# Half of v ahead of the position products, h stored early and placed by variant, k kept in SBUF

**Profile.** The page is one execution under the profiler, slowest core; times in us unless marked ns, Lnnn a source line. Parts: engine busy times, 40 slices in busy tenths (PEclk is TensorE's granted clock), DMA queues, the critical chain, the costliest instruction groups (busy, mean ns, idle before and its releaser), DMA issues.

```text
span 372.6 us, 4317 instructions; the slowest of 8 cores (362.2 to 372.6 us)
## 1 busy us (share of the span) xinstructions
PE 326.1 (88%) x1627; PEld 177.2 (48%) x1627; DVE 217.4 (58%) x307; ACT 238.9 (64%) x285; POOL 37.1 (10%) x49
## 2 busy tenths in 40 slices
PE   2878999999899959899899699999879897979980
PEld 1658983544333424334488599434333333323440
DVE  2888424063994809493954960807639392929280
ACT  1185439597598948796215651899849796958720
POOL 7260605000000000000003250000000000000000
PEclk9995558899899989999858655699989999989995
DMA  7245895395958697200001779539695969620011
GB/s 175 47 72 98 202 348 107 34 136 60 131 65 113 76 105 82 26 2 0 1 3 29 110 128 375 117 32 142 71 114 63 119 75 116 76 20 1 2 35 57
DMA packets 17884, 33.20 MB, mean 89 GB/s; under 512 B 3224, under 2 KB 9688, under 8 KB 17600
## 3 DMA queue, kind: packets, MB, share of 16 engines
q1 hardware_dynamic: 15360, 24.15, 46.9%
q0 software_dynamic: 2384, 8.63, 7.2%
q10 hardware_dynamic: 112, 0.07, 0.1%
HBM read 11.09 MB, written 8.13 MB: 52 GB/s over the span
## 4 chain that ended last, share of the span: by engine, by line
PE 56%; DMA 20%; DVE 10%; SPq 7%; ACT 3%; issue 2%; ACTq 0%
PE scores L579 20%; DMA q<-scratch_h 18%; PE acc L590 16%; PE scores L563 5%; DVE q_parts L837 4%; PE scores L572 3%; PE acc L572 3%; DMA qk_bias<-in_L_qk_bias 2%; PE scores L503 2%; SPq L440 2%; PE acc L563 2%; DVE inverses L868 2%; SPq L434 2%; DVE late L878 2%; PE scores L535 1%
## 5 line engine op out<-in xcount | busy, mean ns | idle before, releaser
L734 ACT ACTIVATE probs_ring<-scores 128x1024 f32<-128x1024 f32 x192 | 185.8, 1021 | 47.0 <-PE scores L579 47.0
L579 PE MATMUL scores<-q,k 128*128 128x512 f32 x384 | 121.7, 441 | 17.6 <-DMA q<-scratch_h 17.0
L579 PEld LDWEIGHTS scores<-q,k 128*128 128x128 f32 x384 | 68.7, 199 | 110.1 <-issue 55.5
L590 PE MATMUL acc<-probs_ring,v 128*32 128x512 f32 x768 | 106.8, 629 | 1.2 <-ACT probs_ring L734 1.2
L853 DVE CAST q<-q 112x2048 fp32r<-112x2048 f32 x36 | 41.9, 1220 | 19.4 <-DMA q<-split 9.4
L866 DVE LOAD_MASK_SELECT sums<-acc x28 | 0.2, 9 | 83.1 <-PE acc L590 83.1
L868 DVE RECIPROCAL inverses<-sums 128x512 f32<-128x512 f32 (+1 forms) x14 | 40.5, 2896 | 0.5
L878 DVE TENSOR_TENSOR late<-acc,inverses 32x512 f32<-32x512 f32 (+3 forms) x56 | 34.2, 611 | 1.8
L590 PEld LDWEIGHTS acc<-probs_ring,v 128*32 128x32 f32 x768 | 15.4, 110 | 38.5 <-issue 33.0
L486 POOL CAST q_parts<-q_parts 32x1024 fp32r<-32x1024 f32 x12 | 12.4, 1033 | 149.5 <-ACT q_parts L704 148.6
L563 PE MATMUL scores<-q_parts,tables 96*128 96x192 f32 x96 | 21.2, 399 | 0.0
(11 more groups left out here) (91 smaller groups left out, 220.7 us busy)
## 6 DMA issues: line engine op xcount, KB each, us to landing
q<-split SPq DMA_DIRECT2D x24, 256.0 KB, 7.7
scratch_h<-q POOLq DMA_DIRECT2D x8, 640.0 KB, 11.6
q<-scratch_h SPq DMA_DIRECT2D x40, 128.0 KB
q<-q_parts SPq DMA_DIRECT2D x12, 256.0 KB, 4.7
k<-scratch_k SPq DMA_DIRECT2D x24, 128.0 KB, 8.3
scratch_k<-late POOLq DMA_DIRECT2D x2, 1024.0 KB, 8.3
q<-q_parts SPq DMA_DIRECT2D x12, 128.0 KB, 5.3
k<-late SPq DMA_DIRECT2D x12, 128.0 KB, 4.1
```

The source lines that it names most:

```text
L579: last = nc.tensor.matmul(dst[:, half(n)], t.k[p % 2][:, e, bass.ts(KEY_TILES[s], 128)], t.q[p % 2][:, KEY_TILES[s] % VARIANTS, e, half(n) ...
L590: last = nc.tensor.matmul(t.acc[p % 2][VW * m:VW * (m + 1), :], t.v[:, 2 * p + e, KEY_TILES[s], :], probs[:, e, half(n)], start=(s == 0), ...
L734: nc.scalar.activation(t.probs[n % P_RING][:, e, :], score_buffer(t, m)[:], ACT.Exp, bias=-SHIFT).then_inc(S.exp_done, 1)
```

**Starting point.**

| | us |
|---|---|
| median of 3 runs | 374.08 |
| lowest and highest | 372.88, 374.14 |
| the profiled execution's own time | 374.43 |
| its span, core 5, the slowest | 372.6 |
| busy: TensorE, ScalarE, VectorE, GpSimd | 326.1, 238.9, 217.4, 37.1 |
| chain that ended last: TensorE, DMA, VectorE | 56%, 20%, 10% |

**Computes.**

```python
q, k, v = split(qkv(group_norm(x)))                  # 12 heads of 16 channels, 1024 positions
attn = einsum('bqc,bkc->bqk', q * SCALE, k)
rel_h = einsum('bhwc,hkc->bhwk', r_q, Rh)            # 32 rows of positions a query
rel_w = einsum('bhwc,wkc->bhwk', r_q, Rw)            # 32 columns of positions a query
attn = attn.reshape(..., h, w, h, w) + rel_h[:, :, :, :, None] + rel_w[:, :, :, None, :]
x = x + softmax(attn) @ v @ proj_w + proj_b
```

**Change tried.** The value weights and the tables of positions are split on GpSimd and not on VectorE. Two of the four units of v are multiplied ahead of the position products, in banks of their own, and the last split of k comes after the position products. The exponential's table is asked for right after the normalisation. k is no longer stored in DRAM; every pair reads it from SBUF. Both parts of h are stored as soon as each is there, in a scratch with whole rows of 1024, and are loaded by variant, each with a semaphore of its own; a pair starts with its first variant. v is held as 48 columns a pair, with one column of ones that both heads use. The products that fold the bias move to the end of the opening. In the core of the diff below the order of the q and k products, the waits and the tiles are shown too.

```diff
@@ -100,7 +100,7 @@
 def h_loads(p):
-    return 2 * 2 * (p // 2 + 1)
+    return 2 * ((p + 1) // 2)
...
-def prologue_bank(t, j):
-
-    return t.banks[j % len(t.banks)]
+REL_BANKS = (0, 1, 2, 3, 6, 7)
 def rel_bank(t, u):
-    return prologue_bank(t, QK_UNITS + u)[:, 0:LINES * LINE]
+    return t.banks[REL_BANKS[u % len(REL_BANKS)]][:, 0:LINES * LINE]
 def v_bank(t, u):
-    return prologue_bank(t, QK_UNITS + REL_UNITS + u)[:, 0:2 * C]
+    return t.acc[u % 2][:, 0:2 * C]
...
-        self.k_stored = sem("k_stored")
         self.h_stored = sem("h_stored")
         self.rows = [sem(f"rows{i}") for i in range(2)]
         self.keys = [sem(f"keys{i}") for i in range(2)]
-        self.h_rows = [sem(f"h_rows{i}") for i in range(2)]
-        self.h_lo_row = sem("h_lo_row")
+        self.h_first = sem("h_first")
+        self.h_rows = [[sem(f"h_rows{i}{v}") for v in range(VARIANTS)] for i in range(2)]
...
-        self.lora_b = sb("lora_b", [4, 3, C])
+        self.lora_a = sb("lora_a", [4, 3, C])
+        self.lora_b = sb("lora_b", [2 * (N // 128), 3, C])
+        self.table_rows = sb("table_rows", [QROWS, TABLE])
...
+        self.v = sb("v", [128, PAIRS, KTILES, 3 * HD])
         self.probs_ring = sb("probs_ring", [128, P_RING, 2, N])
         self.sums = sb("sums", [128, BANK])
         self.inverses = sb("inverses", [128, BANK])
@@ -291,7 +290,6 @@
         self.in_range = sb("in_range", [1, 1], I32)
         self.minus1 = sb("minus1", [1, 128])
         self.row_max = sb("row_max", [128, 2, N // 128])
-        self.max_t = sb("max_t", [2 * (N // 128), 128])
...
@@ -381,22 +378,24 @@
     nc.vector.tensor_tensor(t.w_lo[:], t.w[:, :, 0:2 * C], t.w_hi[:].bitcast(F32), ALU.subtract).then_inc(W.w_split, 1)
-def split_value_weights(nc, dve, t, W):
-
-    nc.vector.tensor_copy(t.wv[:, 0], t.w[:, :, 2 * C:3 * C]).then_inc(W.wv_set, 1)
-    dve.wait_ge(W.wv_set, 1)
-    nc.vector.tensor_tensor(t.wv[:, 1], t.w[:, :, 2 * C:3 * C], t.wv[:, 0].bitcast(F32), ALU.subtract).then_inc(W.wv_set, 1)
-
-
-def set_tables(nc, dve, t, W, G):
-
-    dve.wait_ge(W.table_loaded, 16)
-    dve.wait_ge(G.gaps_set, 1)
+def split_value_weights(eng, t, W):
+
+    eng.tensor_copy(t.wv[:, 0], t.w[:, :, 2 * C:3 * C]).then_inc(W.wv_set, 1)
+    eng.wait_ge(W.wv_set, 1)
+    eng.tensor_tensor(t.wv[:, 1], t.w[:, :, 2 * C:3 * C], t.wv[:, 0].bitcast(F32), ALU.subtract).then_inc(W.wv_set, 1)
+
+def set_tables(eng, t, W, G):
+
+    eng.wait_ge(W.table_loaded, 16)
+    eng.wait_ge(G.gaps_set, 1)
     own = t.tables[:, 1:].rearrange("p (n b) -> p n b", b=2)[:, :, 0]
-    nc.vector.tensor_copy(own, t.table_rows).then_inc(W.table_hi, 1)
-    dve.wait_ge(W.table_hi, 1)
+    eng.tensor_copy(own, t.table_rows[:]).then_inc(W.table_hi, 1)
+    eng.wait_ge(W.table_hi, 1)
     low = own[QPART:2 * QPART]
-    nc.vector.tensor_tensor(low, t.table_rows[QPART:2 * QPART], low.bitcast(F32), ALU.subtract).then_inc(W.table_set, 1)
+    eng.tensor_tensor(low, t.table_rows[QPART:2 * QPART], low.bitcast(F32), ALU.subtract).then_inc(W.table_set, 1)
+    eng.wait_ge(W.table_set, 1)
 def table_window(t, is_w, line, b):
@@ -408,14 +407,14 @@
-def place_first_h(eng, t, part, placed):
+def place_first_h(eng, t, S, part):
     rows = t.q[0][MAIN + KROWS * part:MAIN + KROWS * (part + 1)].rearrange("p v e n -> p (v e) n").bitcast(F32)
     for b in range(2):
         for g in range(COLBLOCKS):
             eng.dma_start(rows[:, :, bass.ts(2 * g + b, GRID // 2)], t.h_parts[part][b::2, 0, bass.ts(g, GRID // 2)].bitcast(F32)
-                          ).then_inc(placed, 16)
+                          ).then_inc(S.h_first, 16)
 def sync_layer(nc, sp, t, S, G, scratch, exact):
@@ -426,18 +425,15 @@
         sp.dma_start(t.q[i][Q_LAST:MAIN, 0].bitcast(F32), t.q_parts[2 * QPART:QROWS, p, :].bitcast(F32)).then_inc(S.rows[i], 16)
     def place_k(p, i):
+        slot, first = (0, QPART * p) if p < 2 else (1, QPART * (p - 2))
         for part, at in ((0, 0), (1, HD), (0, Q_LAST)):
-            if p < 2:
-                source = (t.k_hi, t.k_lo)[part][0][QPART * p:QPART * (p + 1), :]
-            else:
-                source = scratch["k"][QPART * (p - 2):QPART * (p - 1), part]
-            sp.dma_start(t.k[i][at:at + HD].bitcast(F32), source).then_inc(S.keys[i], 16)
+            sp.dma_start(t.k[i][at:at + HD].bitcast(F32), (t.k_hi, t.k_lo)[part][slot][first:first + QPART, :]).then_inc(S.keys[i], 16)
     def place_h(p, i):
-        for part in range(2):
-            for b in range(2):
-                rows = t.q[i][MAIN + KROWS * part:MAIN + KROWS * (part + 1)].rearrange("p v e (g b n) -> p (v e g) b n", g=COLBLOCKS, b=2)
-                sp.dma_start(rows[:, :, b].bitcast(F32), scratch["h"][part, p - 1, b]).then_inc(S.h_rows[i], 16)
+        for v in range(VARIANTS):
+            for part in range(2):
...
@@ -455,21 +451,24 @@
     place_k(0, 0)
     place_k(1, 1)
     sp.wait_ge(S.rel_hi, TABLE_UNITS)
-    place_first_h(sp, t, 0, S.h_rows[0])
+    place_first_h(sp, t, S, 0)
+    sp.wait_ge(S.rel_lo, TABLE_UNITS)
+    place_first_h(sp, t, S, 1)
     sp.wait_ge(S.rel_hi, REL_UNITS)
     place_w(0, 0)
+    sp.wait_ge(S.rows[0], 16 * rows_loads(0))
     place_w(1, 1)
-    sp.wait_ge(S.h_rows[0], 16 * h_loads(0))
-    sp.wait_ge(S.h_lo_row, 64)
+    sp.wait_ge(S.h_first, 16 * 8)
     sp.wait_ge(S.h_stored, 64)
     place_h(1, 1)
     for p in range(PAIRS):
         if 1 <= p < PAIRS - 1:
             sp.wait_ge(S.s_done, 2 * KTILES * p)
+            place_w(p + 1, (p + 1) % 2)
...
             place_q(p + 1, (p + 1) % 2)
-            place_w(p + 1, (p + 1) % 2)
-            sp.wait_ge(S.k_stored, 16)
+            if p == 1:
+                sp.wait_ge(S.qk_lo, QK_SPLITS)
             place_k(p + 1, (p + 1) % 2)
             place_h(p + 1, (p + 1) % 2)
         if exact:
@@ -484,14 +483,15 @@
     for p in range(PAIRS):
         pool.wait_ge(S.qk_hi, p + 1)
         nc.gpsimd.tensor_copy(t.q_parts[QPART:2 * QPART, p, :], t.q_parts[0:QPART, p, :].bitcast(F32)).then_inc(S.q_again, 1)
-    pool.wait_ge(S.rel_lo, TABLE_UNITS)
-    place_first_h(pool, t, 1, S.h_lo_row)
-    pool.wait_ge(S.qk_lo, QK_SPLITS)
-    pool.dma_start(scratch["k"], t.late[:, 1:QUADS]).then_inc(S.k_stored, 16)
     for part in range(2):
+        if part == 0:
+            pool.wait_ge(S.rel_hi, TABLE_UNITS)
+        else:
+            pool.wait_ge(S.rel_lo, TABLE_UNITS)
         for b in range(2):
-            dst = scratch["h"][part, :, b].rearrange("u k n -> k u n")
-            pool.dma_start(dst, t.h_parts[part][b::2, 1:PAIRS].bitcast(F32)).then_inc(S.h_stored, 16)
+            dst = scratch["h"][part].rearrange("k u (g b n) -> k (u g) b n", g=COLBLOCKS, b=2)[:, :, b]
+            src = t.h_parts[part][b::2, 1:PAIRS].rearrange("p u (g n) -> p (u g) n", g=COLBLOCKS)
+            pool.dma_start(dst, src.bitcast(F32)).then_inc(S.h_stored, 16)
 def tensor_layer(nc, pe, t, S, W, proj_w, G, exact, clock, hooks, x_moved=None):
@@ -523,18 +523,34 @@
     PRODUCTS = [(0, 0, 0), (0, 1, 0), (1, 0, 0), (1, 1, 0), (0, 0, 1), (1, 0, 1)]
     pe.wait_ge(W.w_hi_set, 1)
-    for u in range(QK_UNITS):
+    order = [(u, m) for ms in (range(4), range(4, 6)) for u in range(NHALF) for m in ms]
+    order += [(u, m) for u in range(NHALF, QK_UNITS) for m in range(len(PRODUCTS))]
+    for i, (u, m) in enumerate(order):
         tile, n = divmod(u, NHALF)
-        for m, (c, w_part, x_part) in enumerate(PRODUCTS):
-            if u == 0 and m == 1:
-                pe.wait_ge(W.w_split, 1)
-            if u == 0 and x_part == 0 and w_part == 0:
-                pe.wait_ge((S.x_hi0, S.x_hi1)[c], 1)
-            if u < NHALF and x_part == 1:
-                pe.wait_ge(S.x_lo, NC2 * u + c + 1)
-            last = nc.tensor.matmul(t.banks[u], (t.w_hi, t.w_lo)[w_part][:, c, bass.ts(tile, 128)],
-                                    (t.x_hi, t.x_lo)[x_part][:, c, half(n)], start=(m == 0), stop=(m == len(PRODUCTS) - 1))
-        last.then_inc(S.qk_done, 1)
+        c, w_part, x_part = PRODUCTS[m]
+        if i == 1:
+            pe.wait_ge(W.w_split, 1)
+        if u == 0 and x_part == 0 and w_part == 0:
+            pe.wait_ge((S.x_hi0, S.x_hi1)[c], 1)
+        if u < NHALF and x_part == 1:
+            pe.wait_ge(S.x_lo, NC2 * u + c + 1)
+        last = nc.tensor.matmul(t.banks[u], (t.w_hi, t.w_lo)[w_part][:, c, bass.ts(tile, 128)],
+                                (t.x_hi, t.x_lo)[x_part][:, c, half(n)], start=(m == 0), stop=(m == len(PRODUCTS) - 1))
+        if m == len(PRODUCTS) - 1:
+            last.then_inc(S.qk_done, 1)
+
+    def value_unit(u):
+        if u >= 2:
+            pe.wait_ge(S.rel_lo, REL_UNITS - len(REL_BANKS) + u - 1)
+        for s in range(2):
+            for m, (c, w_part, x_part) in enumerate(PRODUCTS):
+                last = nc.tensor.matmul(v_bank(t, u)[:, C * s:C * (s + 1)], (t.x_hi, t.x_lo)[x_part][:, c, bass.ts(2 * u + s, 128)],
```

(172 more changed lines are left out.)

1 line of the change is left out of this document (added).

**Effect.** Change in run time: -4.6%.

| | before | after |
|---|---|---|
| median, us | 374.11 (4 runs) | 356.73 (4 runs, 355.96 to 357.8) |
| ratio | | 0.954, 95% interval 0.9495 to 0.9592 |
| span of the profiled execution's slowest core | 372.6, core 5 | 354.7, core 2 |

A forecast was written before the change was run, and what follows sets the result against it. The prediction took TensorE's idle time at the boundaries between pairs of heads and in each layer's opening as what could give time back: 374 - 15 (boundaries) - 4 (low clock) - 9 (openings) = 346 us, range 335 to 357.

The forecast's parts named there:

- The pairs of heads: Boundaries between pairs of heads: 15 of 17.0 us of TensorE idle time to go, and some 4 us of low clock.
- idle time at the boundaries between pairs: Before the score products TensorE waits 17.0 us in all for h rows from DRAM; 15 us expected to go.
- low clock behind it: Around a pair boundary the granted clock falls to 0.63 for 4 us; some 4 us expected back over both layers.
- the table load of the exponential: In each layer's opening, the exponential's table load of 1.28 us leaves the path; counted as 1.4 us a layer.
- the early start on the first variant: At pair boundaries, a pair needs only its first variant's h rows to begin; part of the 15 us, not sized alone.
- k out of DRAM: At pair boundaries, k no longer passes through DRAM; named beside the early start for the 15 us, not sized alone.
- The opening: Each layer before its first scores: 3 us and 1.4 us a layer expected back, 9 us together.
- the w rows as a cap on more: End of the opening: it leans on the first w rows, which cap any further gain from a high clock.
- the term for v: Opening: half of v, 5.3 us, moves into TensorE's 7.3 us wait for q's low parts; counted as 3 us a layer.
- 8.9 us at most were needed: End of the opening, kernel before: low w row issued at 44.28 us, scores begin at 53.16 us.
- the stores of h as a danger: Opening: h stores in smaller pieces could delay the first w rows 4 us a layer beyond what v hides.
- The rival that was given: Late w rows in the opening and pair boundaries kept by eight issues a pair: about 380 us; slower had chance 0.05.

**Why the prediction was right at the pairs of heads and wrong in the opening.**

**The pairs of heads: right, and sized a little low.** The prediction took 15 us of idle time at the boundaries between pairs, 4 us of low clock behind it and 2.8 us for the table load of the exponential, 21.8 us in all. It counted the table load to the opening, but before the change that load stood behind the first scores (53.93 against 53.16 us). By the mean of the cores the pairs became 26.8 us shorter, from first scores to last in both layers, and the wait for h rows, 17.0 us on the slowest core before, does not occur any more. What low clock and table load gave by themselves is not told apart. This is the main cause of the measured outcome. With the stores and loads of h alone put back, TensorE waited 19.3 us for them and the kernel took 385.6 us, 27.6 us above the changed one. (These runs are from other chips, where the changed kernel stands at 358 to 360 us and the kernel before at 375 to 377.)

**Which part of it: not as argued.** The prediction put the early start on the first variant first, and k out of DRAM beside it. With each pair made to wait for all four variants, the pairs took 7.5 us more in the trace, and the kernel 362.5 us, 2.6 us above the changed one. So little more than a quarter of the 26.8 us hangs on the early start while the loads are short. The rest goes with the new shape of the h transfers: rows of 4 KB instead of 1 KB, and a pair's load of 17.5 us instead of 22.0, against some 17 us of scores that cover it. The piece size alone was not tried, and with it the number of transfers went from four to eight a pair. Nor was the early start tried with the long loads, where it could be worth more. k from SBUF did not bring the gain: it was kept in the run that put the h transfers back and lost all of it.

**The opening: wrong, the step that failed.** The prediction counted 3 us a layer for half of v moved into TensorE's wait, with the w rows as a cap on more. v did end 4.5 and 5.2 us earlier, but the first scores came 3.8 and 3.0 us later, because they wait for the w rows in both layers. With v put back behind the position products the time was the same (ratio 0.957 against 0.954). So the term for v was worth nothing while the w rows come this late, and a cost of 6.8 us over both layers stood in the place of a gain of 6. That is 12.8 us worse than predicted; the pairs did 5.0 us better, and the stretch between the layers, where the prediction expected no change, 2.0 us worse. Together these are 9.8 of the 10.7 us between 346 and 356.7. The measured time lies at the upper edge of the range of 335 to 357 us, with runs from 356.0 to 357.8 on both sides of it.

The term for v is hidden and not refuted. With v behind the position products, v and the fold products end 43.1 us after the start of the q and k products in layer 1, and v 36.9 us in layer 2. With the issues moved the scores began at 39.5 and 36.2 us, so v would then hold them up by an estimated 3.6 and 0.7 us. This was not run.

**Why the w rows came late.** The prediction took from the kernel before that 8.9 us at most were needed from their issue to the scores, and held them to be issued as early. It named the stores of h as a danger, by their data, at 4 us a layer beyond what v hides, and left that out of the sum. What it did not see is the order on one queue. Eight small transfers of the first h rows now stand ahead of the w rows on SyncE, and while GpSimd's stores run each issue takes up to 1.6 us instead of 0.66. On the slowest cores they last 10.2 us, where four took 2.7, and the high w row is issued at 48.95 instead of 43.65 us; by the mean of the cores it is issued 3.9 and 3.0 us later. With the low four issued from GpSimd, as before, it was issued at its old time, and the kernel took 351.3 us (ratio 0.934), with the low stores held back until the w rows had landed 350.1 us (ratio 0.930), with all stores held back 352.4 us (ratio 0.938). Either of the first two takes about 3 us a layer from the opening. Both together were not tried.

**The rival that was given.** A kernel of 380 us was to come of late w rows and of boundaries that stay as they are. The first half happened, at 3 to 4 us a layer, though more by the queue of issues than by the stores' data; the second did not.

**What to carry to other kernels.**

When a load runs for as long as the work that hides it, its length counts at every turn: look at what it moves on how many DMA engines, and make the pieces long, before arranging for an early start. When work is taken off a path, look at what else ends there, and find the transfer that will end last, with everything that its queue has to issue before it. A store that nobody needs soon should wait until the transfers that are needed have landed, as long as its own reader does not come to wait: with all four stores of h held back, TensorE waited 2.5 us for pair 1's h rows.

**What the runs showed of the hardware.**

A DMA issue on SyncE is not of fixed length. With no stores beside them the eight issues of the first h rows took 0.60 to 0.72 us each. With GpSimd's stores of h under way, the last five of the eight took 1.5 to 1.6 us each on the slowest core, and the issue of the high w row behind them 1.98.

A transfer into eight partition rows keeps about half of the 16 DMA engines busy: their share was 0.52 to 0.61 while h rows were all that moved. The Trainium skill, page "DMA: Bandwidth & Descriptors", section "Why a DMA increments its semaphore by 16 and not by 1", says that a transfer is spread over the largest number of engines, at most 16, that divides the slowest dimension of both sides. By that rule eight rows go to eight engines; the trace agrees. The same page, section "Issuing engines are not separate DMA queues", says that issuing from several engines saves only issue time. The traces agree: with the four low transfers of the first rows issued from GpSimd, the high w row was issued 3.8 and 3.3 us earlier and the first scores came 3.2 and 3.7 us earlier. The page calls that time usually small beside the transfer; here it was not, as eight issues took 10.2 us.

At this width the size of a piece counts. Into eight partition rows, packets of 1 KB from DRAM moved at 53 to 71 GB/s in the kernel before, and at 50 to 67 with the h transfers put back; packets of 4 KB moved at 78 to 90.

TensorE's clock did not follow idle time alone. In the kernel after there is no wait ahead of the position products, and still the granted clock fell within them, on core 2 with TensorE busy throughout:

```profile
30.00:32.00 2.00, 2.00 (x19) 1.96 (x19) 1.94 (x3) 1.26 (x3) 0.68 (x1) 1.00 0.83 98
...
34.00:36.00 2.00, 2.00 (x13) 2.00 (x12) 1.66 (x3) 1.36 (x4) 0.00 (x0) 0.76 0.72 152
36.00:38.00 2.00, 2.00 (x11) 2.00 (x11) 1.24 (x4) 1.13 (x3) 0.00 (x0) 0.50 1.11 158
```

The level fell from 2.4 to 1.2 GHz at 35.0 us and came back at 62.3, 4 us after the first scores. Filling the wait with v did not keep the clock up, it only moved the fall: by the mean of the cores from 28.4 us before to 32.6 us.
